# Graph attention layer: marks of nodes with an edge, for eight groups of tiles, made in the setup with two buffers

### What is the reference?

```python
h = x @ Wn.T + bn
e = edge_attr @ We.T + be
a = leaky_relu(sum((h[src] + e) * attn, -1), 0.01)
m = segment_max(a, dst)
a = exp(a - m[dst])
a = a / (segment_sum(a, dst)[dst] + 1e-16)
out = segment_sum(h[src] * a[..., None], dst)
return layernorm(x + relu(out))            # eps 1e-5
```

### What was edited?

The marks of groups 0 to 7 (EARLY_MARKS = 8) are all made before the softmax of the first spans, in program order between the storing of the edge terms and the wait for their gather. hot_high and hot_low get a second buffer, and the counts of these groups alternate between the two banks A[0] and A[1], which are not otherwise used yet. TensorE transposes the first scores ahead of the marks. In the loop, groups 1 to 7 are skipped; the others are made as before. To make room, `below`, a tile of the setup, moves into a part of X that is idle then, as float32 in place of bfloat16.

```diff
+EARLY_MARKS = 8
-        below = sb("below", [P, TB, FIRST_COLS], BF16)
-        hot_high = sb("hot_high", [P, MS, MS, HS], BF16)
-        hot_low = sb("hot_low", [P, MS, LOW], BF16)
+        hot_high = sb("hot_high", [P, 2, MS, MS, HS], BF16)
+        hot_low = sb("hot_low", [P, 2, MS, LOW], BF16)
+        below = part_of_X(6, TB * FIRST_COLS).rearrange("p (a b) -> p a b", a=TB)
-        counts, has = pC[0:MR_ROWS, 0:LOW], pC[:, MS * LOW:MS * LOW + MT]
+        has = pC[:, MS * LOW:MS * LOW + MT]
+        def counts(m):
+            bank = A[m % 2] if m < EARLY_MARKS else pC
+            return bank[0:MR_ROWS, 0:LOW]
@@ GpSimd, setup
-            pool.memset(hot_high[:, :, :, :], 0.0).then_inc(s_own, 1)
+            pool.memset(hot_high[:, :, :, :, :], 0.0).then_inc(s_own, 1)
@@ TensorE
             def count_edges(m):
                 pe.wait_ge(s_hot, 2 * (m + 1))
-                if m:
-                    pe.wait_ge(s_has, m)
+                if m >= EARLY_MARKS:
+                    pe.wait_ge(s_has, m)
+                elif m >= 2:
+                    pe.wait_ge(s_edges_of, m - 1)
                 for i in range(MS):
-                    mm = pe.matmul(counts, hot_high[:, i, :, :], hot_low[:, i, :], start=(i == 0),
-                                   stop=(i == MS - 1), skip_group_check=True)
+                    mm = pe.matmul(counts(m), hot_high[:, m % 2, i, :, :], hot_low[:, m % 2, i, :],
+                                   start=(i == 0),
+                                   stop=(i == MS - 1), skip_group_check=True)
                 mm.then_inc(s_count, 1)
             def spread_counts(m):
                 pe.wait_ge(s_edges_of, m + 1)
+                if m:
+                    pe.wait_ge(s_has, m)
                 pe.matmul(has, edges_of[0:MR_ROWS, :, :], own_tile[0:MR_ROWS, :], start=True, stop=True,
                           skip_group_check=True).then_inc(s_spread, 1)
@@ TensorE, before the loop
                 mark_banks()
+                turn_scores(0)
                 count_edges(0)
-                spread_counts(0)
-                turn_scores(0)
+                for m in range(EARLY_MARKS):
+                    if m + 1 < EARLY_MARKS:
+                        count_edges(m + 1)
+                    spread_counts(m)
                 turn_alphas(0)
@@ TensorE, in the loop
-                    if slot == COUNT_SLOT and m < NM:
+                    if slot == COUNT_SLOT and EARLY_MARKS <= m < NM:
                         count_edges(m)
-                    if slot == SPREAD_SLOT and m < NM:
+                    if slot == SPREAD_SLOT and EARLY_MARKS <= m < NM:
                         spread_counts(m)
@@ VectorE
             def hot(m):
-                if m:
-                    dve.wait_ge(s_count, m)
+                if m >= 2:
+                    dve.wait_ge(s_count, m - 1)
@@ VectorE, before the loop
                 hot(0)
-                place_edges(0)
-                mark_nodes(0)
+                for m in range(EARLY_MARKS):
+                    if m + 1 < EARLY_MARKS:
+                        hot(m + 1)
+                    place_edges(m)
+                    mark_nodes(m)
                 scores(range(SCORED_BEFORE, SCORED_BEFORE + 4))
                 softmax(0, "z", "leaky", "runmax", "segmax", "shifted")
@@ VectorE, in the loop
-                    if m < NM:
+                    if EARLY_MARKS <= m < NM:
```

More of the change, by code:

```diff
@@ L1414, in hot @@
             def hot(m):
-                if m:
-                    dve.wait_ge(s_count, m)
-                diagonal = hot_high[:, :, :, :].rearrange("p i j h -> p (i j h)")
+                if m >= 2:
+                    dve.wait_ge(s_count, m - 1)
+                diagonal = hot_high[:, m % 2, :, :, :].rearrange("p i j h -> p (i j h)")
                 diagonal = bass.AP(tensor=diagonal.tensor, offset=diagonal.offset,
                                    ap=[diagonal.ap[0], [(MS + 1) * HS, MS], [1, HS]])
-                for i, to, n in ((0, diagonal, HS), (1, hot_low[:, :, :], LOW)):
+                for i, to, n in ((0, diagonal, HS), (1, hot_low[:, m % 2, :, :], LOW)):
                     dve.tensor_tensor(to,
@@ L1430, in place_edges @@
                 dve.tensor_tensor(edges_of[0:MR_ROWS, :, :],
-                                  counts.unsqueeze(1).broadcast_to([MR_ROWS, HT, LOW]),
+                                  counts(m).unsqueeze(1).broadcast_to([MR_ROWS, HT, LOW]),
                                   own_high[0:MR_ROWS, :, :], ALU.mult).then_inc(s_edges_of, 1)
```

### What did one profiled run look like?

The page is one execution under the profiler, slowest core; times in us unless marked ns, Lnnn a source line. Parts: engine busy times, 40 slices in busy tenths (PEclk is TensorE's granted clock), DMA queues, the critical chain, the costliest instruction groups (busy, mean ns, idle before and its releaser), DMA issues.

```text
span 658.5 us, 12898 instructions
## 1 busy us (share of the span) xinstructions
PE 589.9 (90%) x3402; PEld 531.5 (81%) x3402; DVE 586.3 (89%) x2484; ACT 499.9 (76%) x1143; POOL 435.8 (66%) x400
## 2 busy tenths in 40 slices
PE   1589429989999999999999999999999999999990
PEld 1478329878989988899989989999999999999990
DVE  2599558999999999999999989999999999889772
ACT  3642115579989889799889979989998998999771
POOL 4247577788878887877888788877877851034432
PEclk9855559999999999999999999999999999999996
DMA  8978478227878777678777878887777775659633
GB/s 252 370 230 312 66 252 270 60 83 241 248 220 269 246 220 240 216 250 260 227 237 243 256 222 254 254 252 225 249 239 251 234 224 193 193 193 312 221 124 122
DMA packets 137267, 148.66 MB, mean 226 GB/s; under 512 B 13928, under 2 KB 125695, under 8 KB 137194
## 3 DMA queue, kind: packets, MB, share of 16 engines
q1 hardware_dynamic: 117070, 119.09, 55.3%
q0 software_dynamic: 15536, 26.45, 15.0%
q10 hardware_dynamic: 4588, 2.28, 1.3%
HBM read 111.51 MB, written 56.41 MB: 255 GB/s over the span
## 4 chain that ended last, share of the span: by engine, by line
PE 53%; DVE 30%; DMA 6%; issue 4%; POOL 2%; SPq 2%; ACT 1%; POOLq 0%; DVEq 0%; ACTq 0%
PE R L1090 34%; PE A L1080 17%; DVE junk L1185 6%; DVE X L1447 6%; DVE stats L1453 5%; DVE M L1411 4%; DVE X L1172 2%; DMA c_table<-c_lin 2%; PE pC L1045 1%; DVE ea_own L1172 1%; POOL rstd L787 1%; SPq L608 1%; DMA c_lin<-c_out 1%; DMA G<-in_x,srcidx 1%; DMA dsw<-ds_table,win_i 1%
## 5 line engine op out<-in xcount | busy, mean ns | idle before, releaser
L1090 PE MATMUL R<-WT,AT 128*128 128x256 f32 x1564 | 401.8, 384 | 5.8 <-ACT AT L919 4.4
L758 POOL DMA_INDIRECT G<-in_x,srcidx x313 | 328.2, 1049 | 104.0 <-issue 81.3
L1090 PEld LDWEIGHTS R<-WT,AT 128*128 128x128 f32 x1564 | 275.5, 190 | 34.7 <-ACT AT L919 7.5
L1080 PE MATMUL A<-M,G 128*128 128x160 f32 x1252 | 222.7, 301 | 0.7 <-DVE M L1411 0.7
L1080 PEld LDWEIGHTS A<-M,G 128*128 128x128 f32 x1252 | 205.3, 191 | 17.0 <-DVE M L1411 0.8
L928 ACT ACTIVATE R<-bn_all,has_col 128x256 f32<-128x256 f32 x391 | 187.0, 479 | 35.8 <-DVE X L1447 34.3
L934 ACT ACTIVATE X<-X,nmr,rstd 128x256 f32<-128x256 f32 x358 | 210.2, 588 | 4.6 <-DVE nmr L1488 4.6
L1447 DVE SCALAR_TENSOR_TENSOR X<-R,X 128x256 f32<-128x256 f32 x391 | 159.8, 409 | 17.9 <-PE R L1090 16.6
L919 ACT COPY AT<-A 128x320 f32<-128x320 f32 x313 | 131.3, 420 | 45.5 <-PE A L1080 34.0
L1453 DVE BATCH_NORM_STATS2 stats<-X 128x6 f32<-128x256 f32 x391 | 160.2, 410 | 0.0
L1185 DVE CUSTOM_DVE_ANT_0 junk<-G,u_bc 128x256 bf16<-128x256 f32 x313 | 127.5, 410 | 1.0 <-DMA G<-in_x,srcidx 0.9
(11 more groups left out here) (148 smaller groups left out, 280.4 us busy)
## 6 DMA issues: line engine op xcount, KB each, us to landing
X<-in_x SPq DMA_DIRECT2D x97, 512.0 KB, 5.6
out<-X SPq DMA_DIRECT2D x97, 512.0 KB, 3.5
X<-in_edge_attr SPq DMA_DIRECT2D x21, 320.0 KB, 7.2
ea_own<-in_edge_attr SPq DMA_DIRECT2D x18, 320.0 KB, 6.8
G<-in_x,srcidx POOLq DMA_INDIRECT x313, 4.0
ds_table<-in_dst ACTq DMA_DIRECT2D x1, 1552.0 KB
ds_table<-in_src SPq DMA_DIRECT2D x1, 1552.0 KB
c_table<-c_lin SPq DMA_DIRECT2D x1, 1296.0 KB
```

The lines of the kernel that those rows point to most:

```text
L758: pool.indirect_dma_start(G[:, g % RG, :], None, x, bass.IndirectOffsetOnAxis(ap=srcidx[:, g:g + 1], axis=0), bounds_check=N - 1, oob_is_e ...
L1080: mm = pe.matmul(A[g % 2][:, c * SPAN:(c + 1) * SPAN], G[:, g % RG, c * P:(c + 1) * P], M[:, g % MR, :], start=True, stop=True)
L1090: mm = pe.matmul(projected(t), AT[:, c, at:at + P], WT[:, c, :], start=False, stop=(c == KC - 1), skip_group_check=True)
```

### What were the times without the change?

| what | before |
|---|---|
| device time, median of 3 runs | 658.68 us (657.73 to 660.43) |
| profiled execution, its own time | 660.46 us |
| its span | 658.5 us |
| PE busy | 589.9 us (90%) |
| DVE busy | 586.3 us (89%) |
| ACT busy | 499.9 us (76%) |
| POOL busy | 435.8 us (66%) |
| mean granted TensorE clock | 0.936 |
| DMA | 148.66 MB, mean 226 GB/s |

### Did it help?

New time over old: 0.9979, so close to no change.

The kernel became a little faster: 658.00 us (655.87 to 659.53, 20 runs) against 659.07 us before (657.73 to 660.58, 20 runs), a ratio of 0.9979 with a 95% interval of 0.9969 to 0.9988. That is 1.4 us, between 2.0 and 0.8.

What follows compares the result with a forecast made beforehand. The prediction took VectorE, with TensorE close behind, to pace the loop from 111 to 300 us, and TensorE from 300 us on. Loop -5.3 us and setup +2.5 gave -2.8, about 655.8 us, range 652.5 to 660.0.

Steps and rivals of the forecast that it cites:

- the first term: Loop, 111 to 300 us: leaving out the work of groups 1 to 7 gives back about 5.3 us.
- Which engines pace the loop: Loop: VectorE, busy 133.25 of 134 us, sets the pace, TensorE close behind at 130.35; both give back about 5.3 us.
- the counted 0.75 us for each group: Loop, VectorE's work per group: comparisons 0.46 us, placing 0.19, marking about 0.1; 5.3 us in all.
- The setup's cost: Setup: rounds of 2.35 us outlast the wait for edge terms; softmax starts 4 us late, a loss of 2.5 us.
- VectorE's idle time up to 111 us: From 92 to 111 us: 2.3 us idle, which takes up some 1.5 us of the softmax's delay.
- The sum: Whole kernel: -5.3 us in the loop and +2.5 in the setup make -2.8, about 655.8 us.
- The full clock brought early: Setup: if the marks' matmuls bring the full clock early, rounds are 1.6 us, the loss nearly vanishes, time 653.5 us.

### Why the prediction had the direction right and the gain too large

The forecast was 655.8 us, -2.8 us, as -5.3 us in the loop and +2.5 us in the setup. Measured was -1.4 us (-2.0 to -0.8). The time lay in the range and the sum was twice too large. The main cause is the first term: the loop gave back only 2.2 us, because GpSimd had no room in that stretch.

**Which engines pace the loop: wrong, and this is the step that failed.** The forecast saw VectorE busy 133.25 of 134 us and TensorE 130.35, took those two as the engines that pace the loop, and let all 5.3 us of their work come back. It left GpSimd out at 107.68 us busy. But each of GpSimd's gathers is preceded by 0.3 us of issue that the profile doesn't count as busy, 25.3 us in the stretch, and with it GpSimd is full too (107.68 + 25.3 = 133.0 of 134 us). GpSimd also makes the inverse deviations, each behind the gathers that stand before it, and VectorE runs up against both. It waited for GpSimd 1.9, 2.7 and 2.8 us in the three kernels whose loop left out the marks, against 0.3, 1.9 and 0.3 us in the three whose loop made them. With the marks of groups 1 to 7 left out of the loop and nothing paid elsewhere, the kernel was 2.2 us faster (1.4 to 3.0), not 5.3. That GpSimd is what held the rest back was shown by making its 2.9 us powers cheap in two kernels that differ in those marks alone: the same marks were then worth 5.7 us by the ratios, 5.2 by the medians, against 2.5 us with the powers in place, a difference of 3.2 us known to about 1.9. VectorE's recorded waits don't add up to that size, so it rests on the runs. So the counted 0.75 us for each group was right, and what failed is the step from work taken off to time won.

The Trainium skill, Perfetto Trace Analysis, Identifying the Most-Contended Engine, judges Vector, Scalar and GPSIMD by occupancy, the time spent executing slices. By that rule VectorE would be the engine to relieve and GpSimd, at 80% of this stretch, would have room. The two pairs of kernels, in which the same marks were worth 2.5 and 5.7 us and which differ in GpSimd's powers alone, say it had none. Here the measurement decides.

**The setup's cost: right in its mechanism, twice too large.** The forecast had the marks outlast the wait for the edge terms, since spread m stands behind count m+1 and the comparisons of m+2 behind marking m. That is what the trace shows: TensorE waited 0.73 us in every round for VectorE, VectorE 1.29 us for TensorE. A round took 2.12 us, not 2.35, and the softmax started at 90.60 us, not 92.8. That is 1.8 us after its start in the kernel before, and not 4; against edge terms that land at 88.4 us, as they did in the trace of the kernel with the marks made twice, it is 2.2 us. The error is mostly in the rounds: seven of them at 0.23 us less are 1.6 us. Most of it is the count, taken as 1.4 us, where the spread behind it started 1.22 us after the count did. With the marks made early and then again in the loop the kernel took 1.2 us more (0.6 to 1.8), where 2.5 was forecast. The forecast also let VectorE's idle time up to 111 us take up 1.5 us of the delay. Little of that is seen: in that kernel VectorE's add of the first tile was 1.64 us late against the kernel before, the 9th 1.43, the last 1.12. When the rounds were reordered so that the comparisons run during the count, a round took 1.22 us, the softmax waited for the edge terms again (3.80 us), and the kernel was 2.6 us faster than before (1.8 to 3.4): the loop's gain without the setup's cost.

**The sum.** -2.2 in the loop and +1.2 in the setup give -1.0 us. The other parts of the change (buffers, moved tile, order of the first transpose), run with one early group only, were worth +0.3 us (-0.5 to +1.3); they are in both terms, and counted once the sum is -1.3. The change measured -1.4. That the forecast time came close was partly luck: its gain was 3.1 us too large and its loss 1.3 us too large, and the two errors have opposite signs.

**The full clock brought early: it didn't come.** The forecast's better case had the matmuls of the marks raise TensorE's speed in the setup. They didn't: in the last rounds as in the earlier ones twelve counting matmuls took 1.37 us, as the one count had before.

### What carries over to other kernels?

Before taking work off the busiest engine, add up every engine of that stretch, with the issue time that the profile lists as idle: here an engine at 80% busy with 0.3 us of issue ahead of each of 85 gathers was full, and 5.3 us of work taken off another engine gave 2.2. Work moved into a wait is free only if its rounds end before the wait does; write down the program order of both engines in one round, since a second buffer hides nothing where the instruction that would fill it stands behind the one that waits. And when a removal gives less than its work, make the suspected third engine cheap in both kernels and take the difference again.

### What did the runs show of the hardware?

The recorded granted clock of the setup didn't say how fast TensorE ran. In the kernel before it stands at 0.50 from 28 to 98 us, in the kernel after at 1.00, in windows such as these (kernel before, then kernel after):

```profile
60.00:72.00 12.00, 10.86 (x49) 9.74 (x48) 11.93 (x100) 3.19 (x11) 9.56 (x9) 0.50 0.46 130
```

```profile
60.00:72.00 12.00, 10.43 (x48) 9.39 (x49) 11.93 (x98) 2.93 (x9) 9.75 (x8) 1.00 0.42 117
```

Yet twelve counting matmuls took 1.37 us in both setups, and 0.82 us in the loop at 1.00. Three transposes at 34 us took 0.80 us in both. So the matmuls of the setup went at the slow pace in both executions, whatever the record says, and the mean clocks of 0.936 and 0.991 are no difference between the kernels: the kernel before had 0.991 in other runs, and the one after 0.937. The Trainium skill, TensorE: Matmul & The Clock Gate, Seeing it yourself, warns that these clock events have been seen to be unreliable in traces; this pair agrees with it.

The other surprise is the size of GpSimd's powers. Replacing them by products, with the marks as before, made the kernel 4.4 us faster (3.4 to 5.5). In the trace before, VectorE waited 6.8 us for them over the whole span, most of it past 300 us:

```profile
DVE nmr L1488 <- POOL rstd L787: 6.8, 6, 1.8
```

Past 300 us TensorE is full (338.36 of 340 us), so these waits looked harmless. They were not: the kernel with the products was 1.84 us ahead of the kernel before at tile 150 and 3.14 at tile 152, 2.72 at tile 198 and 4.55 at tile 200. These two steps, of 1.3 and 1.8 us, fall on two of VectorE's waits in the kernel before, of nearly the same size:

```profile
316.49 0.17 DVE L1488 SCALAR_TENSOR_TENSOR nmr<-sums,rstd 128x16 f32<-128x16 f32 x1 [1.21 <-POOL rstd L787]
384.28 0.17 DVE L1488 SCALAR_TENSOR_TENSOR nmr<-sums,rstd 128x16 f32<-128x16 f32 x1 [1.75 <-POOL rstd L787]
```

So a stretch in which TensorE was recorded as full still lost what VectorE waited. Why it could, wasn't tried.
